# Row statistics taken where x is written, a context turned in two halves, and loads issued from other blocks, in a two-level perceiver kernel

### What is the reference?

```python
def _layernorm(x, axis=-1, eps=1e-05):
    m = jnp.mean(x, axis=axis, keepdims=True)
    v = jnp.var(x, axis=axis, keepdims=True)
    return (x - m) / jnp.sqrt(v + eps)

x = x + L0_xattn(ctx, ctx, _layernorm(x), mask, W_out, b_out)      # 16 heads, 257 keys
x = x + L0_attn(_layernorm(x), ...)                                # gated delta rule, 4 heads
x = x + L0_ffn(_layernorm(x), ...)                                 # top-1 of 7 experts, and a shared one
x = x + L1_xattn(_layernorm(x), ctx, ctx, mask, Wq, bq, ...)       # one head, 257 keys
x = x + L1_attn(_layernorm(x), Wq, Wk, Wv)                         # 16 heads, then a norm over (32, 128)
x = x + L1_ffn(_layernorm(x), ...)                                 # top-2 of 8 experts

def L1_xattn(query, key, value, mask, Wq, bq, Wk, bk, Wv, bv):
    q, k, v = query @ Wq.T + bq, key @ Wk.T + bk, value @ Wv.T + bv
    scores = jnp.where(mask, -1e9, q @ k.T / jnp.sqrt(128))
    return jax.nn.softmax(scores) @ v
```

### What does the change do?

- `setup` gets one tile of statistics and one semaphore for the whole kernel. Behind each addition to x, VectorE counts the tiles that were written one step earlier (`count_rows`), in all layers but the last; `layernorm` counts only in the first layer. The two halves of the scales become one, and ScalarE scales one tile of eight in place of one of four.
- In the level-1 cross attention's loop the second half of the context of tile i+2 is turned behind the shares of tile i, and ScalarE copies it behind probT.
- The router's weights and the seven small loads of the level-1 cross attention are issued at the start of the level-0 loop; the context and left_b loads, and the experts' loads, are issued in the block behind `layernorm`.

```diff
+def load_early(sp, env):
+
+    i = env.i
+    sp.dma_start(env.router[:, 0:8], i["L0_ffn_router_w"]).then_inc(env.router_here, 16)
+    sp.dma_start(env.wq[:, :], i["L1_xattn_Wq"]).then_inc(env.xattn_here, 16)
...
+def count_rows(nc, env, tiles):
+
+    for t in tiles:
+        nc.vector.bn_stats(env.stats[:, bass.ds(t, 1), :, :].rearrange("p t a b -> p (t a b)"),
+                           env.x[:, bass.ds(t, 1), :].rearrange("p t d -> p (t d)")).then_inc(env.counted, 1)
...
+    env.counts = 0
...
+            if arrivals is not None:
+                for h in range(PARTS):
                     dve.wait_ge(arrivals[h], 16)
-                for t in range(h * PT, (h + 1) * PT):
-                    st.then(nc.vector.bn_stats(stats[:, t, :, :].rearrange("p a b -> p (a b)"), x[:, t, :]))
-
-            def moments(h):
-                r = slice(h * PT, (h + 1) * PT)
-                even, odd = stats[:, r, 0, :], stats[:, r, 1, :]
...
-            def scales(h):
-                r = slice(h * PT, (h + 1) * PT)
-                dve.wait_ge(std_ready, h + 1)
...
-            def normalize(h):
-                for n in range(h * BLOCKS_PART, (h + 1) * BLOCKS_PART):
-                    for t in range(n * GRP, n * GRP + 3):
-                        last = nc.vector.tensor_scalar(xln[:, t, :], x[:, t, :], mean[:, t:t + 1], rstd[:, t:t + 1], ALU.subtract, ALU.mult)
-                    last.then_inc(normal_v, 1)
-
-            statistics(0)
-            moments(0)
-            statistics(1)
-            scales(0)
-            moments(1)
-            dve.wait_ge(rstd_ready, 1)
-            normalize(0)
-            scales(1)
-            dve.wait_ge(rstd_ready, 2)
-            normalize(1)
+                    count_rows(nc, env, range(h * PT, (h + 1) * PT))
+            dve.wait_ge(env.counted, env.counts)
+            even, odd = stats[:, :, 0, :], stats[:, :, 1, :]
+            st.then(nc.vector.tensor_tensor(apart[:, :], even[:, :, 1], odd[:, :, 1], ALU.subtract))
+            st.then(nc.vector.tensor_tensor(square[:, :], even[:, :, 2], odd[:, :, 2], ALU.add)).wait()
+            st.then(nc.vector.scalar_tensor_tensor(apart[:, :], apart[:, :], D / 4.0, apart[:, :], ALU.mult, ALU.mult))
+            st.then(nc.vector.tensor_tensor(mean[:, :], even[:, :, 1], odd[:, :, 1], ALU.add)).wait()
+            nc.vector.tensor_tensor(square[:, :], square[:, :], apart[:, :], ALU.add).then_inc(square_ready, 1)
+            st.then(nc.vector.tensor_scalar(mean[:, :], mean[:, :], 0.5, None, ALU.mult))
+            dve.wait_ge(std_ready, 1)
+            st.then(nc.vector.reciprocal(rstd[:, :], std[:, :])).wait()
+            nc.vector.scalar_tensor_tensor(shift[:, :], mean[:, :], -1.0, rstd[:, :], ALU.mult, ALU.mult).then_inc(rstd_ready, 1)
+            for n in range(NB):
+                for t in range(n * GRP, n * GRP + (LAST if by_act(n) else GRP)):
+                    last = nc.vector.tensor_scalar(xln[:, t, :], x[:, t, :], mean[:, t:t + 1], rstd[:, t:t + 1], ALU.subtract, ALU.mult)
+                last.then_inc(normal_v, 1)
...
-            def root(h):
-                r = slice(h * PT, (h + 1) * PT)
-                act.wait_ge(square_ready, h + 1)
-                nc.scalar.activation(std[:, r], square[:, r], ACT.Sqrt, bias=env.eps5[:, :], scale=1.0 / D).then_inc(std_ready, 1)
-
             def normalize(n):
-                t = n * GRP + 3
-                act.wait_ge(rstd_ready, n // BLOCKS_PART + 1)
-                nc.scalar.activation(xln[:, t, :], x[:, t, :], ACT.Identity, bias=shift[:, t:t + 1], scale=rstd[:, t:t + 1]).then_inc(normal_a, 1)
+                if by_act(n):
+                    t = n * GRP + LAST
+                    nc.scalar.activation(xln[:, t, :], x[:, t, :], ACT.Identity, bias=shift[:, t:t + 1], scale=rstd[:, t:t + 1]).then_inc(normal_a, 1)
...
-            root(0)
-            root(1)
+            act.wait_ge(square_ready, 1)
+            nc.scalar.activation(std[:, :], square[:, :], ACT.Sqrt, bias=env.eps5[:, :], scale=1.0 / D).then_inc(std_ready, 1)
+            act.wait_ge(rstd_ready, 1)
+            normalize(1)
...
         @block.sync
         def _(sp):
+            load_early(sp, env)
             with sp.Fori(1, NQ) as k:
...
                     dve.wait_ge(projected, n + 1)
                     nc.vector.tensor_tensor(env.x[:, n, :], pX_out, env.x[:, n, :], ALU.add).then_inc(added, 1)
+                if is_tile(n - 1):
+                    dve.wait_ge(added, n)
+                    count_rows(nc, env, [n - 1])
...
-            steps(dve, step, 0, NT + 2)
+            steps(dve, step, 0, NT + 3)
...
+                if not isinstance(n, int) or n >= 1:
+                    dve.wait_ge(added, n)
+                    count_rows(nc, env, [TILES * (n - 1) + t for t in range(TILES)])
+                if isinstance(n, int) and n == NB - 1:
+                    dve.wait_ge(added, NB)
+                    count_rows(nc, env, [TILES * n + t for t in range(TILES)])
 
...
 
+        @block.sync
+        def _(sp):
+            r.load_experts(sp, *experts)
...
-                nc.vector.tensor_tensor(env.x[:, g, :], env.x[:, g, :], y[:, g, 0, :], ALU.add)
+                nc.vector.tensor_tensor(env.x[:, g, :], env.x[:, g, :], y[:, g, 0, :], ALU.add).then_inc(collected, 1)
+                if m >= 1:
+                    dve.wait_ge(collected, m)
+                    count_rows(nc, env, range((m - 1) * TILES_BLK, m * TILES_BLK))
+                if m == NB - 1:
+                    dve.wait_ge(collected, NB)
...
             def prefetch(sp):
                 sp.dma_start(mask_u[:, :, :], mask_in.rearrange("(t b) q k -> (b q) t k", b=TB)).then_inc(mask_here, 16)
-                sp.dma_start(wq[:, :], i["L1_xattn_Wq"]).then_inc(const_in, 16)
-                sp.dma_start(wk[:, :], i["L1_xattn_Wk"]).then_inc(const_in, 16)
-                sp.dma_start(wv[:, :], i["L1_xattn_Wv"]).then_inc(const_in, 16)
-                sp.dma_start(bq[:, :], i["L1_xattn_bq"].unsqueeze(1)).then_inc(const_in, 16)
-                sp.dma_start(bk[:, :], i["L1_xattn_bk"].unsqueeze(1)).then_inc(const_in, 16)
-                sp.dma_start(bv[:, :], i["L1_xattn_bv"].partition_broadcast(P)).then_inc(const_in, 16)
-                sp.dma_start(left[:, :], ctx_in[:, LEFT, :]).then_inc(const_in, 16)
-                for j in range(QUAD):
-                    load(sp, j, j)
-                for b in range(TB):
-                    sp.dma_start(left_b[b * S:(b + 1) * S, :, :], ctx_in[b::TB, LEFT, :].partition_broadcast(S)).then_inc(left_here, 16)
...
+                for j in range(QUAD):
+                    load(sp, j, j)
+                for b in range(TB):
+                    sp.dma_start(left_b[b * S:(b + 1) * S, :, :], ctx_in[b::TB, LEFT, :].partition_broadcast(S)).then_inc(left_here, 16)
+
...
+            def take_context(i, s, h):
+                act.wait_ge(ctx_turned, 2 * (i + 2) + h + 1)
+                nc.scalar.activation(ctxT[:, s, 2 * h:2 * h + 2, 0:LEFT].rearrange("e b (p c) -> e b c p", c=KC),
+                                     pC[:, h, :].rearrange("e (b c p) -> e b c p", b=2, c=KC), ACT.Copy).then_inc(ctxT_ready, 1)
+
...
                 if is_tile(i + 2):
                     s = j % 2
-                    for h in range(2):
-                        act.wait_ge(ctx_turned, 2 * (i + 2) + h + 1)
-                        if h == 0:
-                            need(act, scored, i + 1)
-                        nc.scalar.activation(ctxT[:, s, 2 * h:2 * h + 2, 0:LEFT].rearrange("e b (p c) -> e b c p", c=KC),
-                                             pC[:, h, :].rearrange("e (b c p) -> e b c p", b=2, c=KC), ACT.Copy).then_inc(ctxT_ready, 1)
+                    need(act, scored, i + 1)
+                    take_context(i, s, 0)
                     nc.scalar.activation(ctxT[:, s, :, LEFT], leftT[:, bass.ds((i + 2) * TB, TB)], ACT.Copy).then_inc(ctxT_ready, 1)
                 if is_tile(i):
                     act.wait_ge(prob_turned, i + 1)
                     need(act, attended, i)
                     nc.scalar.activation(probT[:, :, :], pP[:, 0:KC * P].rearrange("p (c q) -> p c q", c=KC), ACT.Copy).then_inc(probT_ready, 1)
+                if is_tile(i + 2):
...
                     nc.vector.scalar_tensor_tensor(env.x[:, t, :], bcast(pY[:, 0:D], 1, 1), share[:, o:o + 1], env.x[:, t, :], ALU.mult, ALU.add).then_inc(added, 1)
+                if is_tile(i - 2):
+                    dve.wait_ge(added, i - 1)
+                    count_rows(nc, env, [i - 2])
...
         def _(pe):
+            def turn_context(h, slot):
+                for b in (2 * h, 2 * h + 1):
+                    for c in range(KC):
+                        at = ((b % 2) * KC + c) * P
+                        last = nc.tensor.transpose(pC[:, h, at:at + P], ctx_n[:, slot, b, c, :], env.ident[:, :])
+                last.then_inc(ctx_turned, 1)
+
...
                     need(pe, ctxT_ready, 3 * (i + 2))
```

(106 more changed lines are left out.)

3 lines of the change are left out of this document (removed).

### What does the profiler show before the change?

One profiled execution on the slowest core, in us unless ns is written; L12 is line 12 of the kernel. 1 busy time (PEld: TensorE's weight loads), 2 busy tenths in 40 slices (PEclk: granted clock), 3 DMA queues, 4 the chain that ended last, 5 costly groups with the idle time before them and its releaser, 6 DMA issues. The chain is left out here.

```text
span 1955.5 us, 57759 instructions
## 1 busy us (share of the span) xinstructions
PE 1397.7 (71%) x21186; PEld 1052.1 (54%) x21186; DVE 1248.4 (64%) x3896; ACT 988.8 (51%) x2628; POOL 608.5 (31%) x622
## 2 busy tenths in 40 slices
PE   3888888888677368986599986886318843079890
PEld 2666666666555343443379954554116632079890
DVE  5899898998577955665535546445118967456562
ACT  3888888887364245662235414665115642045450
POOL 2455454543111033321330060110015510560606
PEclk7999999999688678996799997998759975589995
DMA  6233232320101200002211115341470223132323
GB/s 145 56 79 82 73 86 70 85 71 13 20 2 68 94 1 1 1 1 76 74 42 47 43 44 115 109 150 48 87 171 2 43 44 89 38 91 63 95 58 87
DMA packets 155516, 125.47 MB, mean 64 GB/s; under 512 B 18568, under 2 KB 145360, under 8 KB 155344
## 3 DMA queue, kind: packets, MB, share of 16 engines
q1 hardware_dynamic: 149200, 110.43, 21.6%
q0 software_dynamic: 6144, 12.60, 2.2%
HBM read 90.46 MB, written 32.54 MB: 63 GB/s over the span
## 5 line engine op out<-in xcount | busy, mean ns | idle before, releaser
L469 ACT ACTIVATE a_prob<-a_prob,a_bias 128x256 f32<-128x256 f32 x512 | 252.8, 496 | 16.0 <-DVE a_score_l L552 15.9
L532 DVE CUSTOM_DVE_ANT_0 a_prob<-a_pS,a_mask_f 128x256 f32<-128x256 f32 x512 | 186.2, 420 | 32.0 <-PE a_pS L658 21.3
L433 POOL TENSOR_TENSOR a_spreader<-a_share,a_qmask 128x512 f32<-128x512 f32 x64 | 65.8, 1048 | 195.2 <-DVE a_share L569 195.2
L426 POOL TENSOR_SCALAR a_mask_f<-a_mask_i 128x1028 f32<-128x1028 int32 x32 | 118.9, 3716 | 5.1 <-issue 2.5
L658 PE MATMUL a_pS<-a_ctxT,a_q_heads 32*32 32x256 f32 x4096 | 99.1, 396 | 26.0 <-ACT a_ctxT L456 13.3
L2065 POOL DMA_INDIRECT f_rows<-f_slots_out,f_slot x64 | 62.5, 976 | 126.1 <-issue 72.0
L669 PE MATMUL a_pA<-ident,a_prob 128*128 128x128 f32 x512 | 95.8, 310 | 4.8 <-ACT a_probT L478 4.1
L469 ACT ACTIVATION_READ_ACCUMULATOR a_prob<-a_prob,a_bias 128x1 f32 x512 | 96.5, 188 | 0.0
L669 PEld LDWEIGHTS a_pA<-ident,a_prob 128*128 128x128 f32 x512 | 71.6, 208 | 44.9 <-issue 43.9
L559 DVE COPY a_probT<-a_pB 128x512 f32<-128x512 f32 x128 | 88.0, 688 | 5.9 <-PE a_pB L673 5.9
L2863 PE MATMUL d_pS<-d_kx,d_qx 128*32 128x128 f32 x1024 | 36.8, 285 | 72.6 <-POOL d_kx L2730 70.4
(11 more groups left out here) (533 smaller groups left out, 4138.3 us busy)
## 6 DMA issues: line engine op xcount, KB each, us to landing
a_mask_i<-in_mask_Bx1xSxS_ik SPq DMA_DIRECT2D x128, 128.5 KB, 4.0
a_ctx_n<-in_ctx SPq DMA_DIRECT2D x32, 512.0 KB, 4.0
c_ctx_n<-in_ctx SPq DMA_DIRECT2D x32, 512.0 KB, 3.5
f_slots_in<-zero SPq DMA_DIRECT2D x20, 256.0 KB, 3.2
f_rows<-f_slots_in SPq DMA_DIRECT2D x80, 64.0 KB
f_slots_out<-f_res SPq DMA_DIRECT2D x80, 64.0 KB, 1.6
e_slots_in<-zero SPq DMA_DIRECT2D x10, 256.0 KB, 3.0
e_rows<-e_slots_in SPq DMA_DIRECT2D x40, 64.0 KB, 1.8
```

What stands on the lines that cost most here:

```text
L426: nc.gpsimd.tensor_scalar(mask_f[:, s, :, :], mask_i[:, o, :, :], 0.0, MASKED, ALU.is_equal, ALU.mult).then_inc(maskf_ready, 1)
L433: last = nc.gpsimd.tensor_tensor(spreader[:, w, :, :], bcast(share[:, s, w, :], 2, S), bcast(qmask[:, :], 1, BG), ALU.mult)
L469: last = nc.scalar.activation(prob[:, s, b, g, :], prob[:, s, b, g, :], ACT.Exp, bias=bias[:, s, m:m + 1], scale=SCALE, accum_out=total[:, ...
L532: last = nc.vector.tensor_tensor_reduce(prob[:, s, b, g, :], pS[:, g, e, :], mask_f[:, s, b, 0:KC * P], 1.0, LOWEST, ALU.add, ALU.max, top ...
```

### How fast was the old version?

| | |
|---|---|
| median of 3 runs | 1956.23 us (1956.03 to 1959.64) |
| the profiled execution | 1957.28 us, its span 1955.5 us |
| mean granted TensorE clock | 0.864 of full |
| PE busy | 1397.7 us (71%) |
| DVE busy | 1248.4 us (64%) |
| ACT busy | 988.8 us (51%) |
| POOL busy | 608.5 us (31%) |

### What happened to the run time?

Faster: a run takes 1.2% less time than it did.

| | before | after |
|---|---|---|
| median of the comparison | 1956.13 us (1951.96 to 1959.64) | 1928.79 us (1927.97 to 1931.66) |
| ratio of after to before | | 0.9876 [0.9857, 0.9896] |
| the profiled execution, its span | 1957.28, 1955.5 us | 1931.66, 1929.9 us |
| mean granted TensorE clock | 0.864 | 0.869 |

What follows compares the result with a forecast made beforehand. The prediction took VectorE to set the pace in the layernorms outside the two attention loops. 36 us off there, 5 from the level-1 loop, 17 given back: 24 off 1956.2, so 1932 us, range 1918 to 1946.

Steps and rivals of the forecast that it cites:

- the loads' move: Layernorm blocks: SyncE's issue holds the fourth 2 us beyond the last store, the third by about half a microsecond.
- The layernorm term: Five of six layernorms keep no counting: 6.7 us off each, 33 in all, 36 with what SyncE holds.
- The estimate of the new block: Layernorm without counts: about 1.9 us of moments, 7.4 of scalings, about 2 of tail, so 11.3 us.
- The level-0 attention loop: Counts moved into this loop: all 6.4 us charged, as VectorE is busy 376.65 of 420 us and TensorE 371.40.
- The step that failed: Level-0 attention loop: from VectorE's and TensorE's busy times, all 6.4 us of counts were charged there.
- The shared expert: Counts moved behind the shared expert: 3 us of a layer's 6.4 us exposed.
- The other tails: Counts elsewhere: 4 us exposed in the norm behind self-attention, a tail of 1 to 2 us in the delta gate.
- The level-1 loop: Level-1 attention: half of the context's transposes fit TensorE's 0.36 us wait for probT; 0.16 us a tile, 5 us gained.
- The counterpart that was named: Level-1 attention: ScalarE copies the context half before attnT, so the projection waits in turn; no separate size given.
- The sum: Whole kernel: 36 + 5 - 17 = 24 us off 1956.2.
- The slower ending that was named: Level-0 loop 1 us a tile slower (32 us), level-1 tiles 0.2 us (6 us): 1966 us; slower by over 0.2%: 0.05.

### Why the time came out as forecast, and which steps did not

**The main cause.** Five of the six layernorms no longer count. Their blocks fell from 95.2 us together to 54.8, 40.4 off, and the stages behind the layernorms gave 15.3 us back, so the span fell from 1955.5 to 1929.9 and the median from 1956.1 to 1928.8 us. With the counts put back into the layernorms, and all else kept, each block took about 17.1 us instead of 10.8 to 11.1: 6 us a block, 31 in all, are the counts. That kernel took 1942.05 us, so that after what the counts cost elsewhere they are worth some 13 us net. The other 9.8 us of the blocks (1.4 to 2.0 a block, 3.5 in the fourth) belong to the single half in place of two, the 28 of 32 tiles scaled by VectorE and the moved loads; what the first two are worth apart was not tried.

**The condition.** The blocks could only end at 11 us because SyncE had less to issue in them. With the loads put back where they were, the third and the fourth layernorm took 19.4 and 19.2 us, the kernel 1951.5, and nearly all of the gain was lost. In the kernel before, the same issues cost the fourth block 2.2 us and the third 0.5 (TensorE began 2.53 and 0.84 us behind the last store, where 0.31 is usual), since the counting covered the rest of them: a load that is nearly free beside 18 us of work holds a block of 11 us for 8. The forecast charged the loads' move with 2.5 us, which was right as a difference from the kernel before, and says nothing of how much of the gain hangs on it.

**The layernorm term: right in mechanism, small in size.** The forecast took each later block from 18.0 to 11.3 us, with 2 us more in the fourth and 0.5 in the third: 36 us. Measured: 7.5 to 8.0 a block and 9.5 in the fourth, 40.4. The estimate of the new block (moments, scalings, tail) was 0.5 to 0.8 us too long each time, 3.3 in all: from its start to its last store a block takes 10.5 to 10.8 us, and the tail behind the scalings 1.35 where about 2 was put. Most of the remaining 1.1 is that the old blocks were all put at the fourth's 18.0 us, where the five took 17.6 to 18.8.

**The level-0 attention loop: charged too much.** Because VectorE is busy 377 of 420 us and TensorE 371, the forecast charged all 6.4 us of counts there. The stage grew by 0.6 us from 472.8, and four tiles took 55.67 us instead of 55.39. With this loop's counts alone moved out again four tiles took 55.31 us. So a count of 0.2 us costs a tile 0.06 to 0.09 us, 2 to 3 us over the loop. The size of the whole stage's cost stays open, since with the counts out it took 468.5 us, 4.8 less. The step that failed reads a busy share of 90% as a bound. 43 us of that stretch were still VectorE's waits, and VectorE's busy time hardly rose (376.65 to 376.82 us), in part because an operation that runs slowly beside GpSimd's mask cast got shorter by 3.7 us when the counts pushed it back.

**The shared expert: right sign, wrong size.** The forecast had 3 us of the 6.4 exposed; it was 8.8. None of the counts fell into VectorE's own waits. 20 of the 32 stand ahead of a product that TensorE waits for and lengthen its waits one for one, the other 12 stand at the block's end, ahead of the barrier, and together they are 6.3 us. TensorE, left idle longer, ran its 192 matmuls at a granted clock of 0.87 instead of 0.94 (2.4 GHz is 1.0, the lower level of 1.2 GHz is 0.5), 2.55 us more; the forecast had no term for that. With these 32 counts put back into the next layernorm the block took 56.8 us again, and the kernel 1926.0. With 24 of them ahead of VectorE's own waits and the last eight at the end the clock stayed at 0.94, the block took 58.5 us instead of 65.5, and the kernel 1923.0 us.

**The other tails: right.** The forecast had 4 us behind the norm of self-attention, and the rows give 3.9; for the delta gate it had 1 to 2, and the rows give 1.55.

**The level-1 loop: right.** The forecast had 0.16 us a tile. The tile fell from 3.45 to 3.27 us, and rose to 3.42 when the context was turned in one piece again, with TensorE's 0.36 us wait for the shares back. The counterpart that was named, a wait of the projection, is there with 0.22 us. The whole stage behind the layernorm fell by 3.5 us (144.5 to 141.0), where 5 off and 1 to 2 of tail had been forecast.

**The sum.** 24 us were forecast; the medians give 27 and the spans 25.6. That the total is this close is luck: taken from the two profiled executions two misses cancel, 5.8 too much charged at the level-0 loop and 5.8 too little at the shared expert. What is left is the 4.4 us of the layernorms against 2.9 us in the last stage, which no count was added to and which took 309.4 to 312.9 us over all the kernels measured, wherever its loads were issued; that part is not shown to be an effect of the change. The slower ending that was named, a level-0 loop broken by 1 us a tile, did not show at all. By the forecast's own terms (36 off; 32 and 6 on; some 10.6 for the counts elsewhere) it adds up to about 1969 us and not to the 1966 given.

### What carries over to other kernels?

Work that is taken off an engine in a block bounded by a barrier shortens the block only as far as the next engine's list allows, the issuing queue's included: read that list's end before and after. When work is moved into a loop, its place within the engine's order decides its price and not the engine's busy share: ahead of the engine's own wait it was free, ahead of what another engine waits for it cost its full time and some clock. A count of 0.2 us cost 0.06 to 0.09 us in the steady part of a loop with VectorE busy at 90%, and 0.27 us in a block with it busy at 42%.

### What was unexpected of the hardware?

- VectorE's small two-input operation (128x8) beside GpSimd's cast of the mask. VectorE, then GpSimd, in the timeline before, and then after:

```profile
125.28 0.80 DVE L550 TENSOR_TENSOR a_top<-a_top,a_score_l 128x8 f32<-128x8 f32 x1
...
126.19 0.16 DVE L552 TENSOR_TENSOR a_score_l<-a_score_l,a_top 128x8 f32<-128x8 f32 x1
```

```profile
125.02 3.72 POOL L426 TENSOR_SCALAR a_mask_f<-a_mask_i 128x1028 f32<-128x1028 int32 x1
```

```profile
125.46 0.65 DVE L560 TENSOR_TENSOR a_top<-a_top,a_score_l 128x8 f32<-128x8 f32 x1
```

```profile
125.05 3.72 POOL L436 TENSOR_SCALAR a_mask_f<-a_mask_i 128x1028 f32<-128x1028 int32 x1
```

  It takes 0.17 us when free. Beside the cast it ends 1.06 us after the cast began, in both kernels, whether it was recorded as 0.80 or 0.65 us long, and the next two-input operation (L552) runs at 0.16 us while the cast goes on. Between 60 and 480 us this holds for all 27 that begin within a cast in the kernel before (1.05 to 1.07 us); in after it holds for 21, and the six that begin 1.02 us or more into a cast take 0.17. So the operation is held to a fixed point of the cast and not to its end. The Trainium skill, "SBUF — State Buffer", section "SBUF: two separate sides", says that such a pair excludes each other, with whichever starts first holding the shared ports for the whole instruction. A wait is there, as it says, but the trace has it end 1.06 us into 3.72, and the measurement decides; GpSimd's spans are rough in a profile.
- Four issues of left_b held SyncE for 9.02 us, and through the barrier every engine.
- The second shared block's granted clock of 0.87 for 0.94 came with 0.8, 1.5 and 1.5 us more in three of TensorE's waits, and no other change in its work.
